# Constants multiplied in five waits of TensorE, maxima by halving, and late places added slot by slot on VectorE

## The diff under test

TensorE multiplies constants (a matrix with ones in its first row by the numbers 0 to 511) into a PSUM bank that is free then, in five places: 30 times ahead of the unpacked scores of layer 0's last group, 8 times behind its early sums, 30 times in layer 2's last group when the early places have been gathered, and 5 and 9 times around the unpacked scores of layer 3's last group. The maximum over a place's slots is no longer one reduction with strided input but a row of elementwise maxima that halve the slots in place. In layer 3's last group the two late places are no longer scaled by VectorE and summed by TensorE: VectorE multiplies each slot by its weight and adds it to the output row, one instruction for each of the seven slots, and the addition for nodes without neighbours is made ahead of the late scores.

```diff
--- before.py
+++ after.py
@@ -901,6 +901,11 @@
                 mm(ps_place, ones_bf[:, :], below_count[:, 0:CLASSES].unsqueeze(2).to_broadcast([P, CLASSES, GT]), start=False, stop=True)
                 mm(ps_count, ones_bf[:, :], below_count[:, :], start=True, stop=True).then_inc(placed, 1)
 
+            def stay_busy(bank, count):
+
+                for _ in range(count):
+                    mm(bank[:, :], first_row[:, :], iota16[:, 0:FOLDED], start=True, stop=True)
+
             def permute(g):
                 pe.wait_ge(sel_made, g + 1)
                 for c in range(GT):
@@ -1033,9 +1038,14 @@
                             last = mm(ps_lone, lone_w[:, s, :], record[:, s, 0:C_ONE + 1], start=(s == 0), stop=(s == T - 1))
                         last.then_inc(lone_summed, 1)
                     elif step == "score":
+                        if g == G - 1:
+                            pe.wait_ge(searched, T)
+                            stay_busy(banks[1], 30)
                         unpack_dst(0, g)
                     elif step == "weigh":
                         sums(g, W0)
+                        if g == G - 1:
+                            stay_busy(banks[1], 8)
                     elif step == "late_weigh":
                         sums(G, W0)
                     elif step in ("back_a", "back_b"):
@@ -1072,6 +1082,9 @@
                 pe.wait_ge(own_read, G * HALVES)
                 for g in range(G):
                     unpack(2, g)
+                    if g == G - 1:
+                        pe.wait_ge(gathered_a[g], a_landed(2))
+                        stay_busy(banks[7], 30)
                     for j, (lo, hi) in enumerate(((CUT, GT), (0, CUT))):
                         if j == 0:
                             pe.wait_ge(normed_act, act_norms(2, g))
@@ -1111,13 +1124,17 @@
 
                 pe.wait_ge(unpack_free, 2 * G)
                 for g in range(G):
+                    if g == G - 1:
+                        pe.wait_ge(normed_act, act_norms(3, G - 2))
+                        stay_busy(banks[7], 5)
                     unpack_dst(3, g)
+                    if g == G - 1:
+                        stay_busy(banks[7], 9)
                     if g == 2:
                         bring_home(1, range(HALVES), 0, GT)
                     sums(G + 1 + g, W3)
                     if g == 0:
                         bring_home(0, range(HALVES), 0, GT)
-                sums(2 * G + 1, W3)
                 pe.wait_ge(turn3_made, len(TURNED))
                 pe.wait_ge(home_copied, (len(TURNED) - 1) * HALVES)
                 pe.wait_ge(totals_read, LAST_EARLY + 1)
@@ -1442,7 +1459,7 @@
 
                 if layer and g < G - 1:
                     spill_weights()
-                else:
+                elif layer == 0 or hi == GT:
                     for i, (first, end) in enumerate(runs(lo, hi)):
                         if hi == GT and i == 2:
                             spill_weights()
@@ -1478,13 +1495,35 @@
                         do(last); after()
                 last.then_inc(split_made, 1)
 
+            def open_late(g):
+
+                y = rows_of[3]
+                return do(V.scalar_tensor_tensor(y[:, g * GT, 0:F], h_mean[:, :], no_nbr[:, g:g + 1], own_of[3][:, g * GT, 0:F], ALU.mult, ALU.add))
+
+            def add_late(g, opened):
+
+                y = rows_of[3]
+                got = gat(3, g, W3)
+                done = {0: opened}
+                for k in range(max(DEPTH[0:CUT])):
+                    for c in range(CUT):
+                        if k < DEPTH[c]:
+                            if c in done:
+                                after(done[c])
+                            base = y if c in done else own_of[3]
+                            last = V.scalar_tensor_tensor(y[:, g * GT + c, 0:F], got[:, FIRST_SLOT[c] + k, 0:F], score[:, c, k:k + 1],
+                                                          base[:, g * GT + c, 0:F], ALU.mult, ALU.add)
+                            if k < max(DEPTH[0:CUT]) - 1:
+                                done[c] = do(last)
+                last.then_inc(totals_read, 1)
+
             def add_totals(b):
 
                 _, g, lo, hi = BATCHES[b]
                 y = rows_of[3]
-                dve.wait_ge(totals_ready, b + 1)
                 if lo == 0:
                     do(V.scalar_tensor_tensor(y[:, g * GT, 0:F], h_mean[:, :], no_nbr[:, g:g + 1], own_of[3][:, g * GT, 0:F], ALU.mult, ALU.add)); after()
+                dve.wait_ge(totals_ready, b + 1)
                 for c, n in ((0, 1), (1, 1), (2, 2), (4, 4)):
                     if lo <= c < hi:
                         at = slice(g * GT + c, g * GT + c + n)
@@ -1570,7 +1609,12 @@
 
                 def merge(first, end):
                     rows = slots(got, first, end)[:, :, :, 0:F]
-                    return V.tensor_reduce(totals(got, first, end), rows.rearrange("p c k f -> p c f k"), AX.X, ALU.max)
+                    left = DEPTH[first]
+                    while left > 2:
+                        pairs = left // 2
+                        do(V.tensor_tensor(rows[:, :, 0:pairs, :], rows[:, :, 0:pairs, :], rows[:, :, left - pairs:left, :], ALU.max)); after()
+                        left -= pairs
+                    return V.tensor_tensor(totals(got, first, end), rows[:, :, 0, :], rows[:, :, 1, :], ALU.max)
 
                 def merge_spill(i):
                     k = SPILL[i][0]
@@ -1674,13 +1718,14 @@
                     scores(b, W3)
                     weigh(b, W3)
                     if g == G - 1:
+                        opened = open_late(g)
                         scores(b + 1, W3)
                         weigh(b + 1, W3)
                     if g == 1:
                         turn_rows3(G - 1)
                     add_totals(b)
                     if g == G - 1:
-                        add_totals(b + 1)
+                        add_late(g, opened)
                     else:
                         normalise(3, g, 0, CUT, GT)
                         normalise(3, g, 1, 0, CUT)
```

## The program it belongs to

```python
def gat(adj, rows, s_src, s_dst):             # layers 0 and 3
    e = leaky_relu(s_src[:, None] + s_dst[None, :], 0.2)
    return softmax(where(adj > 0, e, very_low), axis=1) @ rows

def neighbour_max(x, adj):                    # layers 1 and 2
    return max over j with adj[i, j] != 0 of x[j]     # 0 without neighbours

x = layernorm(x + gat(adj, x, x @ attn[:128], x @ attn[128:]))
x = layernorm(x + neighbour_max(x, adj))
x = layernorm(x + neighbour_max(x, adj))
h = x @ W
x = layernorm(x + gat(adj, h, h @ a[:128], h @ a[128:]))
```

## Where the time went without the edit

| | before |
|---|---|
| time, median of 3 runs | 907.6 us (907.15 to 907.61) |
| the profiled execution | 907.75 us, span 906.0 us |
| mean granted clock of TensorE | 0.735 |
| busy: TensorE matmul / VectorE / ScalarE / GpSimd | 441.6 / 498.1 / 243.0 / 567.6 us |
| chain that ended last, by engine | GpSimd 46%, issue 17%, TensorE 15%, DMA 12%, VectorE 6%, ScalarE 3% |
| indirect gathers on GpSimd (L661) into big / work | 305 x 974 ns / 239 x 960 ns |
| maxima on VectorE (L1573) in big / work | 28 x 1111 ns / 28 x 1112 ns |

### Profiler output for the unedited kernel

How to read it: one execution, slowest core, us unless ns; L and a number is a source line. 1 busy time by engine, 2 the same in 40 slices (tenths; PEclk the granted TensorE clock), 3 DMA queues, 4 the chain that set the end, 5 groups by cost and what they waited for, 6 DMA issues and landing times.

```text
span 906.0 us, 10401 instructions
## 1 busy us (share of the span) xinstructions
PE 441.6 (49%) x3650; PEld 375.3 (41%) x3660; DVE 498.1 (55%) x1718; ACT 243.0 (27%) x374; POOL 567.6 (63%) x648
## 2 busy tenths in 40 slices
PE   1556585988696827062617022221224204741947
PEld 0113153767686826062617021221223204741937
DVE  5455686989784663757584424242424404168174
ACT  4757666644122310101010102020202005152420
POOL 4303767627775037777777477777773777777771
PEclk9879688999798868566768655655555757875969
DMA  8999999943224012323232222222221222223231
GB/s 357 427 405 424 405 406 403 401 166 74 53 49 70 25 44 53 76 54 78 54 76 54 55 53 53 77 64 65 76 52 48 53 53 54 54 55 78 54 74 38
DMA packets 36504, 117.96 MB, mean 130 GB/s; under 512 B 10456, under 2 KB 22496, under 8 KB 32096
## 3 DMA queue, kind: packets, MB, share of 16 engines
q1 hardware_dynamic: 17696, 79.29, 22.1%
q0 software_dynamic: 18176, 37.76, 18.4%
q10 hardware_dynamic: 576, 0.20, 0.1%
HBM read 106.61 MB, written 10.60 MB: 129 GB/s over the span
## 4 chain that ended last, share of the span: by engine, by line
POOL 46%; issue 17%; PE 15%; DMA 12%; DVE 6%; ACT 3%; ACTq 0%; POOLq 0%; SPq 0%; DVEq 0%
POOL big L661 26%; POOL work L661 20%; DMA work<-in_adj_dram 10%; PE bank L1003 3%; PE bank L967 3%; PE bank L1107 2%; ACT work L747 2%; PE bank L1033 2%; PE bank L1130 2%; PE bank L886 2%; DMA work<-table,index 1%; DMA work<-table,pack_index 1%; DVE moments L1504 1%; DVE work L1573 0%; PE bank L1087 0%
## 5 line engine op out<-in xcount | busy, mean ns | idle before, releaser
L661 POOL DMA_INDIRECT big<-table,index x305 | 296.9, 974 | 180.4 <-issue 91.4
L661 POOL DMA_INDIRECT work<-table,index x239 | 229.4, 960 | 72.8 <-issue 72.8
L747 ACT ACTIVATE work<-work 128x4096 bf16<-128x4096 uint32 x32 | 115.7, 3616 | 55.2 <-DMA work<-in_adj_dram 45.9
L732 ACT ACTIVATE deviation<-variance 128x6 f32<-128x6 f32 (+2 forms) x30 | 6.1, 203 | 364.9 <-DVE variance L1509 364.8
L886 PE MATMUL bank<-work,fold_w 128*128 128x512 bf16 x246 | 75.1, 459 | 1.0 <-issue 0.7
L1067 PE MATMUL bank<-ranked,sel_mem 128*128 128x128 f32 x512 | 60.3, 282 | 10.7 <-DVE sel_mem L1563 10.7
L1067 PEld LDWEIGHTS bank<-ranked,sel_mem 128*128 128x128 f32 x512 | 60.0, 199 | 11.2 <-DVE sel_mem L1563 11.2
L1573 DVE TENSOR_REDUCE big<-big 128x128 f32<-128x256 f32 (+5 forms) x28 | 31.1, 1111 | 53.5 <-DMA big<-table,index 52.9
L1054 PE MATMUL bank<-big,to_row 128*128 128x128 f32 x96 | 19.2, 388 | 81.5 <-DMA big<-table,index 81.5
L1573 DVE TENSOR_REDUCE work<-work 128x128 f32<-128x256 f32 (+5 forms) x28 | 31.1, 1112 | 46.6 <-DMA work<-table,index 46.1
L1054 PEld LDWEIGHTS bank<-big,to_row 128*128 128x128 f32 x96 | 18.3, 297 | 82.1 <-DMA big<-table,index 48.3
(11 more groups left out here) (265 smaller groups left out, 1028.3 us busy)
## 6 DMA issues: line engine op xcount, KB each, us to landing
work<-in_adj_dram SPq DMA_DIRECT2D x32, 2048.0 KB, 14.1
big<-table,index POOLq DMA_INDIRECT x305, 2.6
work<-table,index POOLq DMA_INDIRECT x239, 2.6
table<-record SPq DMA_DIRECT2D x1, 2112.0 KB, 16.8
table<-ranked SPq DMA_DIRECT2D x8, 258.0 KB, 4.8
sel_mem<-in_x_dram SPq DMA_DIRECT2D x1, 2048.0 KB, 9.3
table<-work SPq DMA_DIRECT2D x4, 390.0 KB, 2.5
table<-record SPq DMA_DIRECT2D x4, 384.0 KB, 2.9
```

Source lines behind the costliest of these rows:

```text
L661: pool.indirect_dma_start(out=got[:, slot, :], out_offset=None, in_=table, in_offset=bass.IndirectOffsetOnAxis(ap=ap, axis=0)).then_inc(la ...
L747: nc.scalar.activation(mask_buf[t % 2], adj_buf[t % 3].bitcast(U32), ACT.Copy, accum_out=row_sum[:, t:t + 1]).then_inc(masked, 1)
```

## Forecast, written ahead of the run

GpSimd's gathers without a pause were taken as the bound (701 to 876 us, likewise layers 1 and 2), so only layer ends and tail counted: 907.6 - 3.3 - 2.5 - 2.5 - 0.35 + 1.2 = 900.2 us, range 896.5 to 904.5.

## Timing with the edit

The edit saved 1.1% of the run time.

The changed kernel takes 897.08 us (median of 4, 896.15 to 897.62) against 907.38 us for the kernel before (median of 4) measured with it; the ratio is 0.9891, 95% interval 0.9872 to 0.9911. In two later sessions the kernel before had medians of 905.56 us (14 runs, 901.52 to 909.81) and 905.8 us (11 runs), so the gain is probably nearer to 8.5 us than to the 10.3 us of the first two medians; the interval allows both.

A forecast was written before the change was run, and what follows sets the result against it.

The forecast's parts named there:

- charge for held gathers: Gathers over VectorE's multiplications last 1.76 us, others 0.94; halving maxima also have two SBUF inputs: 1.2 us charged.
- Layer 0's end: Turn of layer 0, at 0.83 granted clock, loses some 2 us of 12; with the chain before it, 2.5 us gained.
- Layer 2's end: TensorE at half clock there; full clock and shorter reduction of early chunks gain 2.5 us, late chunks landing only at 690.21.
- The tail: After the last gather: packed weights read earlier, no late sums on TensorE, turning starts near 882.8, not 886.13; gain 3.3 us.
- the early totals' time: In the tail: early totals complete near 881.7 us, so the turning starts near 882.8.
- The maxima: Layer 1's end: 640 elements in two reductions take 1.71 us, halved about 1.35; gain 0.35 us.
- The strongest way to a slower kernel: Layers 1 and 2: most of 120 halving steps each hold a gather 0.1 us, 12 us, giving about 911 us.
- The start of the sum: The kernel before's time, 907.6 us, from which the gains were subtracted and to which the charge was added.
- The bound in layer 3: GpSimd issues gathers without a pause from 701 to 876 us and bounds the kernel there.

## Looking back

### Why the prediction was right about the direction and too cautious about the size

**The main cause.** TensorE multiplied constants in waits in which it had stood idle, and so the work behind these waits ran at full clock. With all other parts of the change kept and only the constants left out, the kernel took 904.84 us, as the kernel before (ratio 0.9990, interval 0.9967 to 1.0014); with nothing but the constants added it took 897.81 us, and the whole change 897.08 us. The forecast of 900.2 us, range 896.5 to 904.5, had this cause and held the time, but it came out 3 us too high, and several of its terms were mis-sized. Of these 3 us some 2 are its starting time, 1.2 the end of layer 0 and 1.2 a charge for held gathers that did not come; the tail and layer 3 came out less good than forecast and took back about 1.1. That the total is closer than its terms is in part luck.

**Layer 0's end: forecast 2.5 us, measured 3.7 to 4.2 us.** This term was the main miss. The forecast took 2 us for the turn that stood at 0.83 granted clock and half a microsecond for the chain ahead of it. From the unpacked scores of the last group to the first gather of layer 1 the kernel before needed 45.50 and 44.96 us in two profiles, the changed one 41.28. Up to the last write of layer 0's table the gain is 3.8 us in both; the rest is how soon that write released the gather (4.87 and 4.31 us before, 4.41 after). Two halves make it up: the 192 matmuls of the turn went from 12.76 to 10.88 us, and the chain ahead of it shrank by as much, from 21.84 to 19.96 us, since the 96 matmuls in it (7.39 to 5.52 us) are waited for as well. Those 96 were in a window at 0.74 granted clock, which could have been read before. With layer 0's constants as the only change the kernel took 901.13 us against 905.8: the gain was not given back later.

**Layer 2's end: forecast 2.5 us, measured 2.3 to 2.6 us.** Six transposes went from 1.54 to 0.88 us, the product with W from 2.97 to 1.61 us, and the late places, whose gather lands at a fixed time, became the limit, as forecast. Halving has a share in this term, as forecast: with the constants kept and the reductions put back layer 2 gained 2.1 to 2.3 us. In the profile with the constants alone the clock fell ahead of the late places and layer 2 took 187.29 us, only about 1 us less than before.

**The tail: forecast 3.3 us, measured 2.6 to 2.8 us.** From the scores of the last group to the last turn home the kernel went from 17.34 and 17.14 us to 14.50. The step that failed is the early totals' time: the last turn home was forecast 14.0 us behind the scores (868.8 to 882.8) and came 14.5 us behind them. TensorE finished the early sums 13.2 us behind the scores, not 12.9, and then waited 1.28 us for VectorE's addition. The clock did nearly all of the gain; with the constants kept and the late places back on TensorE the stretch is 14.81 us. Moving the late places is worth 0.3 us with the constants there, because their 1.73 us of sums lay beside VectorE's addition of the early totals, for which the turn waits in any case. With the constants left out and the late places still on VectorE the stretch was 16.24 us, some 1 us less than before; there the additions ahead of it happened to take 4.99 us and not 5.82, so this does not show a larger worth.

**The maxima: forecast 0.35 us gained at layer 1's end, against a charge of 1.2 us for held gathers; measured 0.15 to 0.9 us gained in all.** Halving made VectorE's maxima 16.6 us shorter in sum (62.2 to 45.6 us), and with the reductions back the whole change took 897.23 us, 0.15 us from 897.08. Added to the constants without the late places, halving measured 0.9 us (896.94 us against 897.81, in ranges that overlap); most of that lies in layer 2, in whose profile without halving the clock fell. Nothing waits for the maxima but the ends of layers 1 and 2. At layer 1's end 0.29 us is won, near the forecast, at layer 2's end about 0.6 us up to the table's last write, and the gathers ahead of it take 0.24 us longer with halving, although a second profile of the kernel before shows them nearly as long (173.76 us against 173.77, from the layer's first gather to its last), so that this small price is not certain. The charge had no count of held gathers behind it, and its size failed: in layer 1 the last gather started at most 0.5 us later with halving, in layer 2 the profiles overlap. In the changed kernel no gather of the two layers took longer than 1.07 us. Ahead of layer 2's end one took 1.03 us instead of 0.94, beside the additions of the own rows and not beside a halving step:

```profile
677.10 1.23 DVE L1584 TENSOR_TENSOR ranked<-work,record 128x128 f32<-128x128 f32 x5
...
677.92 1.03 POOL L661 DMA_INDIRECT work<-table,index  x1 [0.30 <-issue]
```

The steps of the halving are short (0.29 to 0.69 us); that this is why they hold so little was not tested. The long multiplications go with a longer hold, in the kernel with the reductions back 0.75 us:

```profile
865.76 1.96 DVE L1468 TENSOR_TENSOR work<-work,score 128x896 f32<-128x896 f32 x2
866.85 1.69 POOL L661 DMA_INDIRECT work<-table,index  x1 [0.30 <-issue]
```

The Trainium skill, SBUF — State Buffer, section "Who interferes with whom", says that a VectorE instruction with two SBUF inputs contends with a GpSimd one that reads SBUF. For the long multiplications the trace agrees (1.69 us against 0.94); for short steps the measured price is much smaller than the forecast made of it. The strongest way to a slower kernel, 12 us by 120 held gathers, did not happen.

**The start of the sum.** The forecast subtracted from 907.6 us. The kernel before later had medians of 905.56 and 905.8 us, and its first profile reached the last group of layer 0 at 284.32 us where seven other profiles, with and without the change, reached it at 280.67 to 281.92. So some 2 us of the distance between the two first profiles is not the change. The gains measured by stages, 3.7 for layer 0, 2.6 for layer 2 and 2.6 for the tail, less 0.5 in layer 3 ahead of its last group's scores, make 8.4 of the 8.5 us between the spans of the second profile of before (903.3 us) and of the changed kernel (894.8 us).

**The bound in layer 3: forecast the gathers up to 876 us; measured TensorE from 831 us on.** GpSimd does issue gathers until then, but the chain that ended last leaves them at 831 us in the kernel before. It goes on through 128 matmuls that bring home the rows of an earlier group, then the third group's sums and their normalising on VectorE, behind which the last group's scores start. TensorE had stood idle for 26.8 us ahead of them, no fill stands there, and they start at half clock (0.50, then 1.00); the 128 matmuls of the same shape at the end, at full clock, take 14.46 us. First before, then changed:

```profile
835.77 16.16 PE L1107 MATMUL bank<-record,big 128*128 128x128 f32 x128
```

```profile
826.98 16.97 PE L1120 MATMUL bank<-record,big 128*128 128x128 f32 x128
```

The 0.5 us that layer 3 lost goes with these 0.8 us, not with the gathers: its last gather starts 173.53 us after its first one, where the kernel before has 174.33. In the eight profiles the 128 matmuls took 15.86 to 17.38 us, and the stretch up to the scores was longest where they took longest. Where they took 15.86 us the scores waited 0.28 us for a gather instead, 167.55 us into the layer. So the two limits lie close together, and a fill in this place could win some 0.6 us (168.17 less 167.55), an estimate: it was not tried.

**What the clock did.** Ahead of layer 2's end TensorE stood idle for 11.67 us, its clock was at 0.50, and the fill ran 4.3 us at 0.50 and then at 1.00. The six transposes behind it took 0.88 us instead of 1.54. The Trainium skill, TensorE: Matmul & The Clock Gate, section "HAM oscillation — how this bites in real kernels", tells how waits between groups of matmuls lower the clock, so that each group starts slowly; the trace agrees, with 5.82 us for the last group's additions after an idle wait and 3.17 us behind the constants.

### What to carry to other kernels

Where TensorE waits on the path and then works at half clock, look at the granted clock stage by stage and fill the wait ahead of the work with matmuls whose result nobody needs; here five fills gave nearly the whole gain. Look for such waits on the chain that ended last, and not only where the gathers stop: one more stood in layer 3. Count what is gained over every matmul that is waited for, the chain ahead of the visible stage too. An engine's saved busy time (16.6 us of maxima) and work moved off another engine (1.73 us of sums) are worth only what something waited for: under 1 us each here.

### What the runs showed of the hardware that was not expected

Behind the same fill of layer 2 the clock can stay or fall: in one profile of four it fell about 3 us after the fill's end and in the three others, of kernels that differ in other parts, it stayed at least to the end of the late places. Layer 2 took 187.29 us there and 186.03 us in a kernel with the same code for that layer. Whether one execution or the kernel made the difference is open. The spread was also narrower with the constants: the four kernels with all of them ran in 895.55 to 898.28 us (17 runs), the kernel before in 901.48 to 909.81 us (29 runs). Halving beat the strided reduction on VectorE clearly in busy time (0.69 and 0.43 us in place of 1.9 us for two places of four slots, 1024 elements a partition), but of the 16.6 us less the kernel's time shows under 1 us.
